# One scheduling change in a fused layer norm, ternary projection and gated scan: where the last weight block, the second gates and the output weights are handled

**Profiler page.** How to read it: one execution, slowest core, us unless ns; L and a number is a source line. 1 busy time by engine, 2 the same in 40 slices (tenths; PEclk the granted TensorE clock), 3 DMA queues, 4 the chain that set the end, 5 groups by cost and what they waited for, 6 DMA issues and landing times.

```text
span 527.2 us, 7962 instructions; the slowest of 8 cores (520.5 to 527.2 us)
## 1 busy us (share of the span) xinstructions
PE 463.0 (88%) x2268; PEld 222.1 (42%) x2268; DVE 340.6 (65%) x516; ACT 218.3 (41%) x206; POOL 152.3 (29%) x393
## 2 busy tenths in 40 slices
PE   0020599979999999999999999999999999999996
PEld 0010144434454545454545444454545454545443
DVE  3533499877777575858585858484858576663643
ACT  0477597462607171615252524334251607070000
POOL 0500125757014241415050606051413233240000
PEclk9999999989999999999999999999999999999999
DMA  8999795585795876796979798959797989583414
GB/s 251 334 343 345 250 263 141 138 231 122 138 253 170 194 199 197 196 175 216 201 199 197 153 192 202 259 122 184 205 178 191 202 197 194 127 151 90 121 40 119
DMA packets 80638, 101.23 MB, mean 192 GB/s; under 512 B 65554, under 2 KB 65810, under 8 KB 74578
## 3 DMA queue, kind: packets, MB, share of 16 engines
q1 hardware_dynamic: 79920, 99.63, 76.8%
q0 software_dynamic: 384, 1.05, 1.6%
q10 hardware_dynamic: 292, 0.05, 0.1%
HBM read 52.48 MB, written 33.55 MB: 163 GB/s over the span
## 4 chain that ended last, share of the span: by engine, by line
PE 79%; DMA 7%; POOLq 4%; SPq 4%; issue 3%; POOL 1%; ACT 1%; DVE 0%; DVEq 0%; ACTq 0%
PE pu L794 64%; DMA wbuf<-wt 7%; PE pab L733 5%; PE pu L749 4%; SPq L302 4%; POOLq L918 2%; PE pu L801 1%; PE pu L811 1%; PE pu L806 1%; PE pu L819 1%; PE pu L834 1%; POOLq L904 1%; POOLq L914 1%; POOL hA L935 1%; PE pu L756 0%
## 5 line engine op out<-in xcount | busy, mean ns | idle before, releaser
L506 DVE SCALAR_TENSOR_TENSOR sx<-pu,scl,sx 128x512 f32<-128x512 f32 x211 | 157.0, 748 | 125.4 <-PE pu L794 67.7
L794 PE MATMUL pu<-wbuf 128*128 128x512 f16 x888 | 202.8, 379 | 0.0
L794 PE MATMUL pu<-wbuf,xnT 128*128 128x512 f16 x672 | 154.2, 379 | 0.0
L794 PEld LDWEIGHTS pu<-wbuf 128*128 128x128 f16 x888 | 86.7, 98 | 102.3
L794 PEld LDWEIGHTS pu<-wbuf,xnT 128*128 128x128 f16 x672 | 65.6, 98 | 79.6
L490 DVE BATCH_NORM_STATS2 bst<-sx 128x6 f32<-128x512 f32 x128 | 78.8, 678 | 15.2 <-DMA sx<-x 15.2
L379 ACT ACTIVATE xnb_s<-sx,nmr,yr 128x1024 f16<-128x1024 f32 x60 | 71.5, 1232 | 30.8 <-POOLq L927 25.4
L905 POOL TENSOR_SCALAR uu<-mv 128x1 f32<-128x1 f32 (+1 forms) x31 | 12.0, 387 | 224.8 <-DVE mv L494 209.7
L387 ACT ACTIVATE sx<-sx,nmr,p1r 128x2048 f32<-128x2048 f32 x32 | 66.5, 2091 | 2.2
L916 POOL TENSOR_SCALAR msq<-yr,uu 128x1 f32<-128x1 f32 x96 | 58.6, 611 | 16.5 <-issue 16.5
L749 PE MATMUL pu<-wbuf,xnT 128*128 128x512 f16 x240 | 57.7, 387 | 1.8 <-DVE wbuf L621 0.9
(11 more groups left out here) (70 smaller groups left out, 265.1 us busy)
## 6 DMA issues: line engine op xcount, KB each, us to landing
sx<-x SPq DMA_DIRECT2D x32, 1024.0 KB, 9.7
y<-sx SPq DMA_DIRECT2D x63, 512.0 KB, 4.6
wbuf<-wt SPq DMA_DIRECT2D x15, 1024.0 KB, 30.2
wbuf<-wl SPq DMA_DIRECT2D x2, 512.0 KB, 32.6
xnT<-xnb_s SPq DMA_TRANSPOSE x60, 3.2
wab_s<-wab POOLq DMA_DIRECT2D x1, 512.0 KB, 13.8
wocv<-wo POOLq DMA_DIRECT2D x1, 256.0 KB, 4.8
wbuf<-wo POOLq DMA_DIRECT2D x2, 128.0 KB, 3.7
```

The costliest lines, as they stand in the source:

```text
L506: vector.scalar_tensor_tensor(out, bank(b), scl[:, :], out, OP.mult, OP.add).then_inc(s_ev, 1)
L794: ins = tensor.matmul(bank(b), left(p, lname, c), right(rname, c, h), start=(fresh and c == 0), stop=(state is None and c == HC - 1), skip ...
```

**Old kernel.**

| what | value |
|---|---|
| median of 3 runs | 528.68 us |
| profiled execution, its own time | 528.92 us |
| its span, slowest core (5) | 527.2 us |
| PE busy | 463.0 us, 88% |
| DVE busy | 340.6 us, 65% |
| ACT busy | 218.3 us, 41% |
| POOL busy | 152.3 us, 29% |
| 16 DMA queues' engines, q1 | 76.8% |

**Task.**

```python
xn = (x - mean(x)) / sqrt(var(x) + 1e-5)            # over the last axis
a = tanh(xn @ Wa.T + ba);  b = tanh(xn @ Wb.T + bb)  # [T, 64]
h[t] = a[t] * h[t-1] + b[t]                          # scan over T
attn = xn + h @ Wout.T + bout
scale = mean(abs(weight))
w_t = clip(round(weight / (scale + 1e-10)), -1, 1)   # ternary
ffn = xn @ (w_t * scale).T + bias
out = x + attn + ffn
```

**Patch.** In the last of the 16 weight blocks each of the seven first groups is mixed as soon as its own product is done, where before all seven were multiplied and then all seven mixed. gate(1) on TensorE stands one group later, and the mixes of groups 8, 9 and 10 follow group 10. On ScalarE norm(4) moves from ahead of gates(1) to behind states(1), and resid(2) ahead of norm(3). On VectorE the statistics of tile 5 follow the seven evictions, scan(1) follows two steps of t3, and the evictions of groups 8, 9 and 10 follow each other. The output weights, which GpSimd loaded with a conversion to bf16 in the DMA, are loaded by SyncE as fp32 into the room of tile 6 and cast by ScalarE; the load of tile 6 waits for that cast.

```diff
@@ -171,6 +171,7 @@
         s_bi = sem("s_bi")
         s_wabl = sem("s_wabl")
         s_wol = sem("s_wol")
+        s_wcv = sem("s_wcv")
         s_wo2 = sem("s_wo2")
         s_brow = sem("s_brow")
         s_ms = sem("s_ms")
@@ -313,10 +314,12 @@
             sync.wait_ge(s_wl, 16)
             load(2)
             load(3)
+            sync.dma_start(out=xs(6)[0:64, :], in_=wo_d[:, :]).then_inc(s_wol, 16)
 
             sync.wait_ge(s_brow, 1)
             load(4)
             load(5)
+            sync.wait_ge(s_wcv, 1)
             load(6)
             turn(2)
             turn(3)
@@ -449,15 +452,16 @@
                 if i == 7:
                     scalar.wait_ge(s_bab, 16)
                     gates(0)
+            scalar.wait_ge(s_wol, 16)
+            scalar.copy(wocv[0:64, :], xs(6)[0:64, :]).then_inc(s_wcv, 1)
             states(0)
             for n in range(1, NP):
                 a, b = 2 * n, 2 * n + 1
                 if n == 1:
                     norm(2)
+                    resid(2)
                     norm(3)
-                    resid(2)
                     resid(3)
-                    norm(4)
                 elif n == 2:
                     norm(6)
                     norm(7)
@@ -467,6 +471,7 @@
                 gates(n)
                 states(n)
                 if n == 1:
+                    norm(4)
                     norm(5)
                     resid(4)
                     resid(5)
@@ -636,21 +641,21 @@
                 if c + 2 in RND_DVE:
                     rounded(c + 2)
             stats(4)
-            stats(5)
             for u in range(NFIRST):
                 plain(u)
+            stats(5)
             plain(7)
             for c in range(0, HC, 2):
                 t1(c)
-            scan(1)
             t3(0)
             t3(2)
+            scan(1)
+            stats(ORD[6])
             plain(8)
             plain(9)
-            stats(ORD[6])
+            plain(10)
             t3(4)
             t3(6)
-            plain(10)
             stats(ORD[7])
             plain(11)
             vector.wait_ge(s_T, 8)
@@ -855,25 +860,30 @@
                     tensor.wait_ge(s_tern, 2)
                     for u in (3, 4, 0):
                         plain_part(u, 0, 1)
-                else:
+                elif c < NCH - 1:
                     tensor.wait_ge(s_tern, c + NPC)
                     for u in range(NFIRST):
                         plain_part(u, c, c + 1)
+                else:
+                    tensor.wait_ge(s_brow, 1)
+                    tensor.wait_ge(s_hrow, 1)
+                    tensor.wait_ge(s_wcv, 1)
+                    tensor.wait_ge(s_tern, c + NPC)
+                    for u in range(NFIRST):
+                        plain_part(u, c, c + 1)
+                        plain_mix(u)
                 if c == 6:
                     tensor.wait_ge(s_wabl, 16)
                     gate(0)
-            tensor.wait_ge(s_brow, 1)
-            tensor.wait_ge(s_hrow, 1)
-            tensor.wait_ge(s_wol, 16)
-            for u in range(NFIRST):
-                plain_mix(u)
             plain(7)
             plain_part(8, 0, NCH)
+            plain_part(9, 0, NCH)
             gate(1)
-            plain_part(9, 0, NCH)
+            plain_part(10, 0, NCH)
             plain_mix(8)
             plain_mix(9)
-            for u in range(10, 15):
+            plain_mix(10)
+            for u in range(11, 15):
                 plain(u)
             gate(2)
             plain(15)
@@ -936,7 +946,6 @@
                                 inv[64:65, :], 1.0 / INV_WN, OP.mult, OP.mult)
             g.drain().then_inc(s_hrow, 1)
             chain(2, 2)
-            g.dma_start(out=wocv[0:64, :], in_=wo_d[:, :]).then_inc(s_wol, 16)
             chain(3, 3)
             chain(4, 4)
             chain(5, 5)
```

**Outcome.** Change in run time: +0.47%.

The changed kernel took 530.62 us in the median of 6 runs, against 527.93 us in 6 runs of the kernel before: a ratio of 1.0047, with a 95% interval of 1.0034 to 1.0059. One of the 6 runs of the kernel before was in the chip's slower state (568.46 us), and the ratio leaves it out. The kernel became slower by half a per cent. The forecast was 523.7 us.

A forecast was written before the change was run, and what follows sets the result against it. TensorE, without idle time from 112 to 500 us on the slowest core, bounds the kernel: 527.2 - 0.86 - 2.69 - 1.69 = 522.0 us for core 5, plus 1.7 us outside the span, makes 523.7 us, range 522.3 to 526.8.

The forecast's parts named there:

- Which stalls go: Core 5, between ternary stage and 112 us: two TensorE stalls and slower matmuls vanish, 0.86, 2.69 and 1.69 us.
- a wait of 0.86 us for the first eviction: Core 5, after the seven mixes: TensorE waits while the eviction stands behind two statistics on VectorE; mixing per group removes it.
- one of 2.69 us for the second pair's states: Core 5: TensorE waits 2.69 us for hA, as gates(1) stood behind norm(4), which waited for GpSimd; removed by the change.
- 1.69 us of slower matmuls: Core 5, behind the hA stall: 16 matmuls take 5.30 us against 3.61 us at a lower granted clock; removed.
- What is added to the path: A ScalarE cast of about 2 us and a later load of tile 6, needed only near 109; neither on the path.
- The sum over the cores: Core 5 goes from 527.2 to 522.0 us, core 3 from 522.5 to about 521.6; all cores gather near 522.
- the short first wait: TensorE's wait for the first eviction after the seven mixes, core 3's only stall there; cores with only this bound the gain.
- The margin of hA(2): Before its first mix in slots, hA(2) has a margin of only some 2 us.
- The other outcome that was named: GpSimd's chain of tile 7 holds gates(2) behind norm(7): about 5 us stall, slower matmuls, about 530 us; no separate chance.
- norm(3) sooner: Dropping the DMA on GpSimd should bring chain(3), and so norm(3) at 96.64 us, forward; no size given.

**Why the prediction was wrong.**

- **Which stalls go: right, and the size was right.** The forecast took out a wait of 0.86 us for the first eviction, one of 2.69 us for the second pair's states, and 1.69 us of slower matmuls behind it, on the slowest core. All are gone, and the stretch from the first ternary matmul to the first slot became 5.53 us shorter there, against 5.24 us forecast. Without the new stall the whole forecast nearly holds: with only the load of tile 7 issued earlier the kernel took 524.57 us, against 523.7 us forecast.
- **What is added to the path: wrong, and this is the step that failed.** The forecast named only the cast of the output weights and the later load of tile 6 as added work, and held both to be off the path. That was so: the cast took 1.88 us and hA(0) came 3 us before its mix. It overlooked what waits for norm(4). SyncE issues the transposes of tile 4 once norm(4) is done, and the load of tile 7 stands behind them. norm(4) went from 100.34 to 110.51 us on core 0, the load from 106.92 to 114.53 us, and VectorE waited 5.27 us for it. GpSimd's chain of tile 7, norm(7), the third gates, the scan and hA(2), the states of the third pair, all followed, and TensorE waited 5.11 us for hA(2) and then ran 2.27 us longer at a lower clock. **This is the main cause:** with the load of tile 7 issued ahead of those transposes and nothing else altered the kernel took 524.57 us against 530.62 us, and with norm(4) alone put back ahead of the gates 524.39 us; the kernel before took 528.29 us beside these two.
- **The sum over the cores: wrong in its effect.** The forecast had all cores gather near 522 us. Four of them had only the short first wait to gain, about 1.0 us, and all eight pay the new stall. From its first ternary matmul to the gate product of the fourth pair TensorE took 79.1 us on four cores and 83.2 to 83.7 us on the other four before, and 83.8 to 85.7 us on all eight after; with the load of tile 7 issued earlier it took 78.2 to 78.9 us. Core 0 gained 1.0 us and lost 5.11 + 2.27 us there, and became the slowest at 528.4 us. Core 5 gained 5.53 us and lost as much again (3.91 + 1.68 us). That its span is still 0.5 us shorter is luck: it began the ternary matmuls 1.07 us later, and its time behind the last matmul was 2.9 us in place of 4.7 us, which the forecast said nothing about.
- **The margin of hA(2): right for the kernel before, wrong for the changed one.** It was put at some 2 us, and hA(2) did end 2.0 us ahead of its first mix in slots on every core of the kernel before. The change itself used this up. With the load in time nothing of it was left, for two reasons. VectorE's statistics of tile 7 began 14.9 us ahead of the first slot, and 16.2 to 17.3 us before; and GpSimd's chain of tile 7 took 10.4 us, against 9.08 us on core 0 and 8.07 us on core 5 before, as more of VectorE's fp16 work fell beside it. So nearly all of VectorE's wait for the load came through to TensorE. The waits of 0.30 to 1.14 us on three cores with norm(4) put back are of the same kind: the load of tile 7 was still 0.45 to 1.30 us late there.
- **The other outcome that was named: right in place and size, only in small part in its cause.** A stall of about 5 us at the first mix of hA(2), slower matmuls behind it and 530 us were forecast as the strongest way to the other side. The stall, the slower matmuls and the time came out so, but the agreement of the size is in part luck: the cause given was GpSimd's chain of tile 7 alone, whose longer run makes 1.28 us of the 7.36 us by which norm(7) came later on core 0; the other 6.08 us are its later start behind the late load. As the late load was not seen, this outcome was left outside the range. With the first two of VectorE's t2 steps moved ahead of the statistics of tile 7, and the load still late, the kernel took 528.44 us and every core still stalled 2.52 us or more; the chain is the smaller part.
- **norm(3) sooner: mis-sized, without effect.** Taking the DMA off GpSimd was to bring norm(3) forward from 96.64 us on core 5. Its chain ended 2.6 us sooner there (93.88 against 96.44 us), but norm(3) then waited for the transposes of tile 2 and started at 96.02 us, 0.62 us sooner. On core 0 it started later than before (96.74 against 94.09 us).

The late load by itself, put into the kernel before, made it take 529.8 us, 0.32% more, with a stall of 0.44 to 2.62 us at hA(2) on every core: it shows the same mechanism without the rest of the change.

**What to carry to other kernels.**

When an operation is moved behind another in an in-order program, list everything that waits for its result, also the DMA queue, and then everything that stands behind that waiter in its own queue. A load that needs nothing from a transpose belongs ahead of it. Where one stall is removed in front of a later wait, work out that later wait's margin on every core with the new start times, since the consumer now comes sooner.

**What the runs showed of the hardware.**

GpSimd's short operations were held up beside VectorE's large fp16 tensor_tensor: a 128 x 1 operation of 0.27 us took 2.33 us and ended 0.06 us after the two t2 instructions beside it, and a chain of 4.83 us with no such work beside it (94.20 to 99.03 us, core 0 after) took 10.36 us next to t2 and the sums. The Trainium skill, SBUF — State Buffer, section "SBUF: two separate sides", says that the two engines share a port pair as an exclusive lock, held for a whole instruction. The trace agrees: the operation of 2.33 us ended only behind VectorE's work. It outlasted two VectorE instructions there, not one.

The cost of a stall was not settled by its length. After 2.19 us of idle time core 1 of the kernel before shows a granted clock of 0.95 from 112 to 137 us; after 2.68 us at the mix of hA(2) core 1 of the kernel with t2 moved ahead of the statistics of tile 7 keeps a mean of 1.000. With the load of tile 7 issued later in the kernel before, core 5 shows 0.83 from 138 to 148 us after 2.10 us of idle time, and core 7 shows 1.00 after 2.62 us. What decides that was not tried.
